# Graph layer with mixture of experts: edges in 18 groups of 18 tiles, batches of 6, in place of 21 groups of 16, batches of 8

### Which function is being tuned?

```python
# graph step, on the layer-normed x
xg  = layernorm(x) @ W_gcn                               # 1250 x 128
msg = xg[src] * edge_weight[:, None]                     # 41250 x 128
h   = segment_sum(msg, dst, 1250) + b_gcn
x   = x + h @ W_fc.T + b_fc
# expert step: the best 2 of 8 experts for each node
probs = softmax(layernorm(x) @ Wr); w, idx = top_k(probs, 2)
x = x + sum over the 2 experts of w * (gelu(layernorm(x) @ W1[e]) @ W2[e])
```

### What does the change do?

The edges are cut into 6 groups of 18 tiles in each of 3 chunks (18 groups, 324 tiles) in place of 7 groups of 16 (20 groups of 16 and a last one of 8, 328 tiles). A tile may span 128 // 18 = 7 targets, so a key has 70 columns. A group fills 126 slots. A batch has 6 tiles, on VectorE, in the banks and in ScalarE's copies alike; before, VectorE's batch had 8 tiles and a bank and a copy had 4. The groups advance by 70 nodes in place of 62, and the five sums end at groups 5, 9, 13, 16 and 18 in place of 5, 9, 13, 17 and 21. The schedule of the node tiles is worked out from those numbers by the same program.

```diff
-GROUP = 16
-GROUPS = 7
+GROUP = 18
+GROUPS = 6
 CHUNKS = 3
 CT = GROUP * GROUPS
 SPAN = P // GROUP
+SLOTS_IN = GROUP * SPAN
 KEYS = TILES * SPAN
...
-STEP = GROUP * P * NODES // EDGES
+STEP = round(GROUP * P * NODES / EDGES)
...
-SUMS = [(0, 5), (5, 4), (9, 4), (13, 4), (17, 4)]
+SUMS = [(0, 5), (5, 4), (9, 4), (13, 3), (16, 2)]
...
-QUAD = 4
-BATCH = 8
+BATCH = 6
 RING = 3
...
 # ScalarE
-                for i in range(tiles_in(g) // QUAD):
-                    if i == BATCH // QUAD and g:
+                for i in range(PER_GROUP):
+                    if i == 1 and g:
                         beside_edges(g)
...
 # VectorE
-                for i in range(tiles_in(g) // BATCH):
+                for i in range(PER_GROUP):
                     if i == 1 and g:
                         node_steps(g - 1, (4,))
...
-                        dve.wait_ge(s_adj_ps, (b - RING + 1) * (BATCH // QUAD))
+                        dve.wait_ge(s_adj_ps, b - RING + 1)
...
 # TensorE
-                for i in range(tiles_in(g)):
+                for i in range(GROUP):
                     t = g * GROUP + i
                     if i == BATCH and g:
                         aggregate(g - 1)
                     if i % BATCH == 0:
                         pe.wait_ge(s_one, t // BATCH + 1)
-                    if i % QUAD == 0 and t >= len(ADJ) * QUAD:
-                        pe.wait_ge(s_adj, t // QUAD - len(ADJ) + 1)
+                        if t >= len(ADJ) * BATCH:
+                            pe.wait_ge(s_adj, t // BATCH - len(ADJ) + 1)
...
-                    if i % QUAD == QUAD - 1:
+                    if i % BATCH == BATCH - 1:
                         ins.then_inc(s_adj_ps, 1)
...
-                pe.wait_ge(s_adj, (g * GROUP + tiles_in(g)) // QUAD)
-                m = tiles_in(g) * SPAN
+                pe.wait_ge(s_adj, (g + 1) * PER_GROUP)
+                m = SLOTS_IN
```

More of the change, by code:

```diff
@@ L33 @@
 SPAN = P // GROUP
+SLOTS_IN = GROUP * SPAN
 KEYS = TILES * SPAN
-assert CT * CHUNKS * P >= EDGES and CT <= P
+assert CT * CHUNKS * P >= EDGES and CT <= P and SLOTS_IN <= P
 FULL_TILES = EDGES // P
@@ L104 @@
 WS = 256.0
-QUAD = 4
-BATCH = 8
+BATCH = 6
 RING = 3
-LAST_GROUP_TILES = -(-(FULL_TILES + 1 - (ALL_GROUPS - 1) * GROUP) // BATCH) * BATCH
 PAIRS = BATCH // 2
-def tiles_in(g):
-    return GROUP if g < ALL_GROUPS - 1 else LAST_GROUP_TILES
+PER_GROUP = GROUP // BATCH
+assert GROUP % BATCH == 0 and BATCH * KEYS <= 512 and FULL_TILES + 1 > (ALL_GROUPS - 1) * GROUP
 TOP = 2
@@ L383, in gnn_moe_kernel @@
         slow_gw = carve(P, HID)
-        slow_iota = adj[:, 0, :, :].rearrange("p b n -> p (b n)")
+        slow_iota = adj_flat[:, 0:PAD_NODES]
         x_rows = nc.dram_tensor("x_rows", [PAD_NODES, DIM], F32, kind="Internal").ap()
@@ L569, in edge_group @@
             def edge_group(g):
-                for i in range(tiles_in(g) // QUAD):
-                    if i == BATCH // QUAD and g:
+                for i in range(PER_GROUP):
+                    if i == 1 and g:
                         beside_edges(g)
-                    q = g * (GROUP // QUAD) + i
+                    q = g * PER_GROUP + i
                     act.wait_ge(s_adj_ps, q + 1)
-                    o = adj[:, g % 2, :, QUAD * i * SPAN:QUAD * (i + 1) * SPAN].rearrange("p b (t s) -> p t b s", t=QUAD)
-                    act.activation(o, ADJ[q % len(ADJ)][:, 0:QUAD * KEYS].rearrange("p (t b s) -> p t b s", t=QUAD, s=SPAN),
+                    o = adj[:, g % 2, :, BATCH * i * SPAN:BATCH * (i + 1) * SPAN].rearrange("p b (t s) -> p t b s", t=BATCH)
+                    act.activation(o, ADJ[q % len(ADJ)][:, 0:BATCH * KEYS].rearrange("p (t b s) -> p t b s", t=BATCH, s=SPAN),
                                    ACT.Copy, scale=1.0 / W_SCALE).then_inc(s_adj, 1)
-                if tiles_in(g) == BATCH:
-                    beside_edges(g)
             def beside_edges(g):
@@ L590, in copy_agg @@
                 act.wait_ge(s_agg_ps, g + 1)
-                m = tiles_in(g) * SPAN
-                act.activation(part_h[0:m, :], AGG[0:m, 0:HID], ACT.Copy).then_inc(s_agg, 1)
+                act.activation(part_h[0:SLOTS_IN, :], AGG[0:SLOTS_IN, 0:HID], ACT.Copy).then_inc(s_agg, 1)
             def node_steps(g, kinds):
@@ L799, in edge_group @@
             def edge_group(g):
-                for i in range(tiles_in(g) // BATCH):
+                for i in range(PER_GROUP):
                     if i == 1 and g:
                         node_steps(g - 1, (4,))
-                    b = g * (GROUP // BATCH) + i
+                    b = g * PER_GROUP + i
                     r = b % RING
                     if b >= RING:
-                        dve.wait_ge(s_adj_ps, (b - RING + 1) * (BATCH // QUAD))
+                        dve.wait_ge(s_adj_ps, b - RING + 1)
                     t0 = b * BATCH
@@ L828, in edge_group @@
                 if g:
-                    node_steps(g - 1, (1, 0) if tiles_in(g) > BATCH else (4, 1, 0))
+                    node_steps(g - 1, (1, 0))
                 if g - 1 in SUM_ENDS:
@@ L1092, in edge_group @@
                         pe.wait_ge(s_one, t // BATCH + 1)
-                    if i % QUAD == 0 and t >= len(ADJ) * QUAD:
-                        pe.wait_ge(s_adj, t // QUAD - len(ADJ) + 1)
-                    o = ADJ[t // QUAD % len(ADJ)][:, i % QUAD * KEYS:(i % QUAD + 1) * KEYS]
+                        if t >= len(ADJ) * BATCH:
+                            pe.wait_ge(s_adj, t // BATCH - len(ADJ) + 1)
+                    o = ADJ[t // BATCH % len(ADJ)][:, i % BATCH * KEYS:(i % BATCH + 1) * KEYS]
                     r, q, u = t // BATCH % RING, i % BATCH // 2, i % 2
@@ L1099, in edge_group @@
                                         start=(k == 0), stop=(k == 1))
-                    if i % QUAD == QUAD - 1:
+                    if i % BATCH == BATCH - 1:
                         ins.then_inc(s_adj_ps, 1)
-                if tiles_in(g) == BATCH:
-                    aggregate(g - 1)
             def aggregate(g):
-                pe.wait_ge(s_adj, (g * GROUP + tiles_in(g)) // QUAD)
-                m = tiles_in(g) * SPAN
+                pe.wait_ge(s_adj, (g + 1) * PER_GROUP)
+                m = SLOTS_IN
                 if g >= 1:
```

### What did one profiled run look like?

How to read it: one execution, slowest core, us unless ns; L and a number is a source line. 1 busy time by engine, 2 the same in 40 slices (tenths; PEclk the granted TensorE clock), 3 DMA queues, 4 the chain that set the end, 5 groups by cost and what they waited for, 6 DMA issues and landing times.

```text
span 319.4 us, 6355 instructions
## 1 busy us (share of the span) xinstructions
PE 243.3 (76%) x2241; PEld 210.2 (66%) x2241; DVE 213.5 (67%) x438; ACT 135.7 (42%) x276; POOL 99.9 (31%) x81
## 2 busy tenths in 40 slices
PE   0267999899879999999995702999999999991000
PEld 0166899798769998999884701777777777760000
DVE  1698899999999999999626784433434333430934
ACT  1407856755548667675324300444343443430000
POOL 3055605325323235332000014322322232037780
PEclk9997999979979999999998555699999999998555
DMA  7930001332320412431000402344445444329687
GB/s 251 301 115 1 3 2 68 114 85 68 101 88 14 130 66 79 161 127 36 2 33 33 166 0 72 105 155 133 154 148 161 134 134 166 101 101 267 195 266 272
DMA packets 21127, 36.79 MB, mean 115 GB/s; under 512 B 2669, under 2 KB 8755, under 8 KB 21095
## 3 DMA queue, kind: packets, MB, share of 16 engines
q1 hardware_dynamic: 15958, 22.68, 20.9%
q0 software_dynamic: 3520, 11.41, 12.9%
q10 hardware_dynamic: 1616, 2.26, 2.2%
HBM read 24.08 MB, written 12.26 MB: 114 GB/s over the span
## 4 chain that ended last, share of the span: by engine, by line
PE 48%; DVE 30%; issue 6%; POOL 6%; DMA 5%; ACT 2%; SPq 1%; POOLq 1%; DVEq 0%
PE bank L1201 12%; PE bank L1214 10%; DVE key_w L823 8%; PE bank L1112 7%; PE bank L1098 6%; DVE one_src L819 4%; DVE one_key L817 4%; PE bank L1188 3%; PE bank L1033 3%; POOL xn L491 3%; PE bank L1146 2%; DVE stats L683 2%; DMA w_row<-in_edge_weight 2%; DMA xt_in<-y_slots,slot_i 1%; DVE xs L852 1%
## 5 line engine op out<-in xcount | busy, mean ns | idle before, releaser
L465 POOL TENSOR_TENSOR w_h<-stage,w_h 128x1024 f16<-128x1024 f32 x16 | 37.4, 2338 | 71.0 <-ACT w_h L538 71.0
L1098 PE MATMUL bank<-key_w,one_src 128*128 128x80 f16 x656 | 54.9, 253 | 5.8 <-DVE key_w L823 5.0
L1098 PEld LDWEIGHTS bank<-key_w,one_src 128*128 128x128 f16 x656 | 49.6, 114 | 9.4 <-DVE key_w L823 8.1
L1112 PE MATMUL bank<-xg,adj 128*128 128x128 f32 (+1 forms) x420 | 54.5, 288 | 0.0
L1112 PEld LDWEIGHTS bank<-xg,adj 128*128 128x128 f32 (+1 forms) x420 | 51.9, 201 | 0.2 <-issue 0.2
L823 DVE TENSOR_TENSOR key_w<-one_key,edge_w 128x1280 f16<-128x1280 f16 x41 | 47.0, 1147 | 0.0
L1201 PE MATMUL bank<-xT_h,w_h 128*128 128x128 f16 x576 | 45.9, 225 | 0.4 <-DVE xT_h L958 0.3
L1201 PEld LDWEIGHTS bank<-xT_h,w_h 128*128 x576 | 40.2, 99 | 5.8 <-issue 1.4
L479 POOL DMA_INDIRECT xt_in<-x_rows,node_i x24 | 22.9, 954 | 55.6 <-PE bank L1188 52.4
L577 ACT ACTIVATE adj<-bank 128x320 f32<-128x320 f32 x82 | 33.5, 439 | 14.5 <-PE bank L1098 14.2
L958 DVE TENSOR_TENSOR xT_h<-bank,xT_h 128x512 f16<-128x512 f32 x24 | 16.6, 691 | 34.1 <-ACT xT_h L636 34.1
(11 more groups left out here) (150 smaller groups left out, 328.7 us busy)
## 6 DMA issues: line engine op xcount, KB each, us to landing
stage<-in_L_ffn_W SPq DMA_DIRECT2D x16, 512.0 KB, 3.8
y_slots<-stage SPq DMA_DIRECT2D x24, 256.0 KB, 2.0
x_rows<-xn SPq DMA_DIRECT2D x10, 256.0 KB, 2.4
out<-xs SPq DMA_DIRECT2D x9, 256.0 KB
xs<-in_x ACTq DMA_DIRECT2D x2, 768.0 KB, 6.9
xs<-in_x SPq DMA_DIRECT2D x1, 768.0 KB
y_slots<-cst SPq DMA_DIRECT2D x3, 256.0 KB, 3.0
cst<-in_constants ACTq DMA_DIRECT2D x1, 411.5 KB, 3.4
```

Source lines behind the costliest of these rows:

```text
L465: pool.tensor_tensor(dest[:, 1, :], stage[:, n % 2, :], dest[:, 0, :], ALU.subtract).then_inc(s_split, 1)
L1098: ins = pe.matmul(o, one_src[:, r, q, :, u], key_w[:, r, q, :, k, u], start=(k == 0), stop=(k == 1))
L1112: ins = pe.matmul(AGG[0:m, 0:HID], adj[:, g % 2, b, 0:m], xg[:, b, :], start=(b == 0), stop=(b == TILES - 1))
```

### How fast was the old version?

| | |
|---|---|
| time, median of 3 runs | 321.07 us (320.48 to 322.43) |
| span of the profiled execution | 319.4 us |
| TensorE matmul busy | 243.3 us (76%) |
| VectorE busy | 213.5 us (67%) |
| ScalarE busy | 135.7 us (42%) |
| GpSimd busy | 99.9 us (31%) |
| chain that ended last | TensorE 48%, VectorE 30% |
| adjacency matmuls (L1098), 656 | 54.9 us |
| aggregation matmuls (L1112), 420 | 54.5 us |
| key_w (L823), 41 | 47.0 us |
| one_src (L819), 41 | 29.1 us |
| one_key (L817), 41 | 23.8 us |

### Did it help?

Run time went up by 2.3%.

The changed kernel takes 329.96 us (median of 4 runs, 326.48 to 331.98), the kernel before 321.46 us (median of 4 runs, 320.48 to 322.43): a ratio of 1.0226, 95% interval 1.0154 to 1.0298. It is slower. Ratios leave out, as disturbed, runs that lie more than 1.5% above the fastest of their kernel, here the highest one of the changed kernel. The profiled execution took 330.84 us, with a span of 329.0 us.

What follows compares the result with a forecast made beforehand. VectorE, a little ahead of TensorE, was taken as the limit in the edges. From 321 us, 5.5 for earlier edges and 2.5 for moved node work came off and 4 for the tail was added: 317 us, 8 times in 10 between 312 and 322.

Steps and rivals of the forecast that it cites:

- TensorE loses 8 to 10 us of work: Edge aggregations and matmuls: three fewer groups save 6.9 us plus three combinations; fewer tiles and columns 1 to 3 us.
- VectorE loses about 3 us, and the stretching of its operations stays: Edge batches: 54 of six take 69 us against 41 in 71; window one-hots save 1 us; stretching stays.
- The edges end 5.5 us earlier, and 2.5 us of node work leave the stage: Edge stage: VectorE limiting, fewer TensorE waits; edges end 5 to 6 us earlier, 2 to 3 us moves out.
- The tail grows by 4 us, for a sixth round and a bank that tiles 7 and 8 share: Behind the last group: six rounds in place of five, a shared bank, a low clock; about 4 us longer.
- The rival named in the prediction: VectorE's 54 smaller batches keep today's pace, tail grows 4 to 5 us: about 325 us; no chance of its own.

### Why was the prediction wrong?

The prediction was 317 us (312 to 322); the kernel went from 321.46 to 329.96 us. The main cause is the tail, the stretch between the last aggregation and the first routing product: it grew from 18.3 to 28.5 us, because the node rounds of 18 groups end later relative to the last group than those of 21. The proof is the kernel before, groups and batches untouched, with only its node rounds, and the sum that they wait for, moved that much closer to the end: it took 332.47 us (327.38 to 332.98), with a tail of 28.7 us.

- *TensorE loses 8 to 10 us of work.* Right in kind and a little low: its busy time in the edge stage, from the first adjacency product to the end of the last aggregation, fell from 121.83 to 110.67 us.
- *VectorE loses about 3 us, and the stretching of its operations stays.* This step failed: its busy time there was 116.02 us and is 116.37 us. The pace of the batches was wrong: the forecast of 1.74 us for a batch of eight and 1.28 us for one of six left out that the next batch's key one-hot waits for the end of the weighting that reads it. Back to back the batches take 1.93 and 1.46 us, 0.241 and 0.243 us a tile, so the smaller batches gained almost nothing. And the stretching did not stay: the 16 operations of VectorE that fall together with GpSimd's weight splits took 24.3 us beyond their usual length before, and 29.3 us now.
- *The edges end 5.5 us earlier, and 2.5 us of node work leave the stage.* Mis-sized: 8 us forecast, 3.2 us measured. VectorE was taken to be the limit, and its own forecast gain was 3 us; for the rest of the 5.5 us the forecast named fewer waits of TensorE, without a number. The waits grew: from its first key one-hot to its last weighting VectorE took 121.0 us before and takes 123.7 us now, and ahead of the adjacency products TensorE waited 11.8 us for the weighted keys, 5.0 us before. What the stage did gain lies behind VectorE's last batch, where 11.3 us were left before and 5.5 us now; toward the end of the stage TensorE had been the fuller engine, with 39.48 us of 40 between 120 and 160 us.
- *The tail grows by 4 us, for a sixth round and a bank that tiles 7 and 8 share.* The direction was right, the size was not: 10.3 us, the largest miss of the sum. The largest part found is the bank. Tile 8's product waits 1.91 us for tile 7's statistics, TensorE's granted clock falls from 1.00 to 0.50 of full speed behind that wait, and the transposition and the logits next in line take 1.06 and 1.72 us in place of 0.60 and 0.96. With banks of its own for tile 8, and without the two waits that the shared ones need, the tail fell by 5.1 us and the kernel took 324.58 us. The sixth round is not a cost by itself: starting the last three tiles together, which removes it, made the kernel slower, 332.40 us.
- *Nothing was foreseen in the front, the stretch before the first adjacency product.* It costs 2.7 us. The last load of each edge input has 106 rows in place of 98, and the edges come at 14.9 us in place of 12.0. Loaded as 96 and 10 rows they came at 12.10 us, and the kernel took 327.05 us.

The parts add up: +2.7 us in the front, -3.2 us in the edge stage, +10.3 us in the tail, 9.8 us against 9.6 us between the spans. The rival named in the prediction, 325 us from a VectorE that keeps its pace and a tail that grows by 4 to 5 us, had two causes that the runs bear out and missed the size of the second, the front, and the 3.2 us that the edge stage gave all the same.

What stays open: the other half of the tail's growth, which is left when tile 8 has its own banks, 5.1 us. In the trace there stand one fc product, two transpositions and two logit groups more than in the kernel before, mostly at the low clock, and between the last logits and the first routing product 5.2 us in place of 4.1; no run undid these alone. Why the stretched operations took 5 us more is read from where the splits fall, and no run moved them by itself.

### What carries over to other kernels?

Work that trails a loop at one step per round is tied to the number of rounds: before making the rounds fewer and larger, count what of the trailing work will land behind the last one, which buffers it shares there, and at which clock it will run. A saving on the engine that is not the limit (here 11.2 us of TensorE) brings little while the limiting engine works: here the stage gained 3.2 us, behind VectorE's last batch alone. Price the limiting engine's loop from one start to the next, waits included, and look at what its operations fall together with on other engines. And a change of a tile count also changes the row counts of the loads: look at their factors.

### What did the runs show of the hardware?

That 106 rows should delay a transfer was not expected. From 11 to 12 us the DMA engines were busy to 0.14 of their time in the changed kernel; with the same rows as 96 and 10 they were busy throughout, and the edges came 2.8 us earlier. With 112 and 98 rows they also came at 12.0 to 12.3 us, in both traces with these row counts, and with 108 and 106 at 14.9 to 15.1 us, in all four. The Trainium skill, on the page "DMA: Bandwidth & Descriptors", in the section "Why a DMA increments its semaphore by 16 and not by 1", says that a transfer issued from SyncE or ScalarE is spread over the largest number of engines, up to 16, that divides the slowest dimension of both its source and its target; by that rule 106 rows use 2 of the 16 engines, 98 rows 14 and 96 rows 16. The trace agrees: 2 of 16 would be a busy share of 0.125, and 0.14 was measured.

The tail's extra matmuls also ran at a lower clock. In the tail TensorE's granted clock was 0.58 of full speed on average, where the kernel before had 0.67. In the changed kernel it was 1.00 (2.4 GHz) up to 170.8 us, the end of the wait of 1.91 us, and 0.50 (1.2 GHz) from 171.95 us to the routing. Four transposing matmuls took 0.60 us at the first level and 1.06 us at the second, and with the wait taken away four groups of matmuls passed ahead of the fall.

A VectorE operation can be held up by an operation of GpSimd that runs beside it. In the edge stage a key one-hot of 0.38 us took 2.20 us beside a GpSimd multiplication of 2.13 us, and a weighting of 0.82 us took 2.76 us beside one of 2.65 us. Not every operation is: the addition of the fc product, with one input in a bank of TensorE's, took its usual 0.69 us beside a GpSimd multiplication of 2.15 us.
